# The beta2 additions of eight row groups go from GpSimd to VectorE, and ScalarE's first instruction asks for the sine table

## The chip, the cores and the metric

The kernel runs on one core of a Trainium2 chip. The core has TensorE (matrix products into PSUM), VectorE (element by element work, statistics, reductions), ScalarE (functions of one input with a scale and a bias, read from a table that has to be loaded), GpSimd (general work on SBUF; here it also issues the indirect transfers, which scatter and gather rows by an index) and SyncE, which issues the plain transfers. Each engine has its own queue and runs it in order; semaphores tie the queues together. The metric is device microseconds from launch to end.

In the views of the profile PE is TensorE, DVE is VectorE, ACT is ScalarE, POOL is GpSimd, SP is SyncE.

## The reference

The input x has 8 x 512 rows of 128 channels. Four blocks are applied, each with a residual connection and a plain layer norm of its input:

```
x = x + attn_a(layernorm(x))     # the "circuit" block
x = x + ffn(layernorm(x))        # experts
x = x + attn_b(layernorm(x))     # attention with random features
x = x + ffn(layernorm(x))        # experts again
```

Only the first block matters here:

```
def attn_a(x):                   # xh = x in 16 heads of 8
    attn = cumprod(cos(xh), axis=-1)
    x1 = layer_norm(x + attn, gamma1, beta1)
    q = cumprod(cos(x1[..., :16]), axis=-1)
    h = relu(q @ w1.T + b1)
    return layer_norm(x1 + h @ w2.T + b2, gamma2, beta2)
```

The block ends in `x + n * gamma2 + beta2`, where n is the normalised sum. The kernel computes it as `n * gamma2 + (x + beta2)`, so `x + beta2` can be made ahead of time. In the expert blocks each row picks its two best of 8 experts, and the rows are sorted by expert, worked on and added up.

## The kernel before

The 4096 rows lie in SBUF as 32 tiles of 128 rows (`x_all`). Four tiles are a group (512 rows, 128 x 512 elements), two groups are a pair, numbered q = 0 and 1 inside it. The first block runs over 4 pairs as a software pipeline: `run_pairs` calls `first_block(i, ...)` on every engine for i = -1 to 4. The call i = -1 is the fill: only the front part (`head`) of pair 0 runs, beside work on the weights. In the call i = 0 the back part (`tail`) of pair 0 runs beside the front part of pair 1, and so on. From i = 1 on a third part (`late`) normalises the result of pair i - 1, chooses the experts of its rows and gives every row its slot; GpSimd then sends the rows to `xs_dram` in indirect transfers, 16 a pair (`send_pair`, line 488). After the last of these the experts start.

The order on an engine is the order in which the code is written; there is no scheduler. What one engine waits for another for is written as `wait_ge` on a semaphore.

The steps that the change and the prediction touch, in the order in which VectorE meets them in one call:

- L931 to L942, `ln_stats`: mean and variance of x ("x"), of the attention sum ("a"), of the block's sum ("s") and of the result ("n"). GpSimd raises the variance to the power -1/2 (L517) and forms the shift (L518), and ScalarE applies them (L647).
- L986, L989, L846: the angle in turns is brought into one period and its magnitude taken (`rt`, which lies in `pair`); ScalarE takes the cosine as a sine (L670, `ct`).
- L825 to L920 (fill only): small copies of constants, which wait for the last weights and for GpSimd's route tables (last of them L483).
- L1005: seven products a group along the heads of `ct`, 14 in all; L1008: the sum with x.
- L830 to L836 (fill only), `finish_weights`: `rf_block`, with which TensorE makes two products (L1442, L1443) that ScalarE copies out (L690, L691) ahead of its next cosine.
- L949 with gamma1, L1029 to L846: the second angle, `q_ang`; ScalarE's L697 takes its cosine `qc`; L1077 multiplies along it; L1090 to L1108 split it for TensorE (L1517, L1526).
- L949 with gamma2 and L1058: the result `xn` of the pair of this call, from `x1b` and `xb_all`, which holds x + beta2.

In this kernel GpSimd fills `xb_all` (`add_beta2`, L508): in the call i = 0 for groups 0 to 3, in the call i = 1 for groups 4 to 7, four additions each. VectorE waits for them at L1057.

On ScalarE, table loads are put in by the compiler ahead of an activation whose function the loaded table lacks. Before, the first activation is an `Identity` and the first sine comes later:

```order
L633 UNCONDITIONAL_BRANCH
L647 ACT_TABLE_LOAD
L647 ACTIVATE pair_0<-x_all,shift_x,rstd_x 128x128 x4
L647 ACTIVATE pair_1<-x_all,shift_x,rstd_x 128x128 x4
L670 ACT_TABLE_LOAD
L670 ACTIVATE ct<-pair_0,half_pi 128x512
```

That is ScalarE's queue from its start, in the kernel before: two table loads.

## Time and profile before

| | |
|---|---|
| median of three runs | 737.16 us (735.11 to 737.4) |
| the profiled execution | 736.29 us |
| its span, first to last instruction | 734.5 us |
| around the span | 1.8 us |
| mean granted TensorE clock | 0.836 of full speed |
| PE busy | 500.6 us (68%) |
| DVE busy | 444.3 us (60%) |
| ACT busy | 359.9 us (49%) |
| POOL busy | 393.4 us (54%) |
| chain that ended last | PE 45%, DVE 20%, POOL 13%, issue 9%, ACT 8%, DMA 3% |

Busy shares over the whole span say little here, since the program has stages with different limits. The first block covers the first 205 us or so. The chain of waits is the view to start from: it is followed back from the last instruction, at each step to what released it. "Issue" in it is time in which an engine waited for nothing that the profile shows. In the timelines a line with x4 merges four instructions; the brackets at its end give the idle time before it and what ended that.

### The profile page before, as it was taken

What the parts mean: (1) busy time and instruction counts of PE and PEld (TensorE: products, weight loads), DVE (VectorE), ACT (ScalarE), POOL (GpSimd) and SP (SyncE); (2) the same over time, 40 slices, a digit from 0 to 9 for tenths busy, and PEclk for the clock granted to TensorE, in tenths of its full rate; (3) what the DMA queues carried; (4) which work ended last, traced back from release to release, by engine and by line L of the source; (5) the groups of instructions that cost most, each with busy time, mean ns of one, the idle gap of its engine ahead of it and who ended that gap; (6) DMA issues with size and microseconds to landing.
All of it is one profiled execution on the core that took longest, in us unless ns stands there. A gap on an engine that the chain in (4) does not pass through costs nothing.

```text
span 734.5 us, 10769 instructions
## 1 busy us (share of the span) xinstructions
PE 500.6 (68%) x3475; PEld 386.7 (53%) x3475; DVE 444.3 (60%) x1603; ACT 359.9 (49%) x584; POOL 393.4 (54%) x491
## 2 busy tenths in 40 slices
PE   1277685813019999990789888888864059999950
PEld 1153453513018999980555656565633049999940
DVE  5988885365103555442878999999843624555425
ACT  4358546432004465441777887788742025545510
POOL 5525458677754777752111144564554636677650
PEclk9887776765559999995699999999986559999985
DMA  6992000101113334323000111000010113343319
GB/s 196 421 425 125 0 23 30 38 31 48 55 46 85 107 109 141 109 75 126 29 29 2 31 41 48 31 27 16 28 38 26 48 47 106 106 136 108 98 40 343
DMA packets 33628, 65.50 MB, mean 89 GB/s; under 512 B 7592, under 2 KB 17072, under 8 KB 31536
## 3 DMA queue, kind: packets, MB, share of 16 engines
q1 hardware_dynamic: 22672, 39.22, 15.1%
q0 software_dynamic: 10912, 25.74, 11.4%
q8 instruction: 21, 0.34, 0.2%
q14 instruction: 23, 0.19, 0.1%
HBM read 28.45 MB, written 36.49 MB: 88 GB/s over the span
## 4 chain that ended last, share of the span: by engine, by line
PE 45%; DVE 20%; POOL 13%; issue 9%; ACT 8%; DMA 3%; SPq 0%; POOLq 0%; DVEq 0%; ACTq 0%
PE TB L1461 18%; POOL xs_dram L488 9%; PE F L1452 4%; PE F L1454 4%; PE F L1453 4%; PE TA L1447 3%; DVE pair L1267 2%; PE TA L1670 2%; PE F L1613 2%; DVE ct L1005 1%; ACT pair L647 1%; PE TB L1703 1%; DVE x_all L1281 1%; PE TA L1640 1%; DVE x_all L1297 1%
## 5 line engine op out<-in xcount | busy, mean ns | idle before, releaser
L560 POOL DMA_INDIRECT y_dram<-pair,scatter_idx x128 | 125.6, 982 | 59.4 <-issue 39.4
L1461 PE MATMUL TB<-ew,hid 128*128 128x128 f32 x1024 | 119.6, 275 | 0.0
L1461 PEld LDWEIGHTS TB<-ew,hid 128*128 128x128 f32 x1024 | 116.9, 192 | 0.4 <-ACT hid L711 0.4
L711 ACT ACTIVATE hid<-F 128x1024 f32<-128x1024 f32 x64 | 65.7, 1027 | 89.1 <-PE F L1454 89.1
L841 DVE CAST xt_part<-TA 128x512 fp32r<-128x512 f32 x32 | 22.1, 692 | 124.5 <-PE TA L1447 124.5
L488 POOL DMA_INDIRECT xs_dram<-features,slot_idx x64 | 67.2, 1050 | 31.5 <-issue 19.2
L488 POOL DMA_INDIRECT xs_dram<-row_buf,slot_idx x64 | 63.9, 998 | 20.9 <-issue 20.9
L1447 PE MATMUL TA<-ident,pair 128*128 128x128 f32 x128 | 20.4, 284 | 60.8 <-DMA pair<-xs_dram,gather_all 60.8
L1452 PE MATMUL F<-xt_part,ew_part 128*128 128x512 f32 x128 | 55.0, 429 | 3.0 <-DVE xt_part L842 3.0
L1454 PE MATMUL F<-xt_part,ew_part 128*128 128x512 f32 x128 | 52.0, 406 | 0.0
L1453 PE MATMUL F<-xt_part,ew_part 128*128 128x512 f32 x128 | 51.6, 403 | 0.0
L1447 PEld LDWEIGHTS TA<-ident,pair 128*128 128x128 f32 x128 | 16.6, 147 | 65.2 <-DMA pair<-xs_dram,gather_all 60.9
L708 ACT ACTIVATE half_tanh<-meta 128x4 f32<-128x4 f32 x32 | 6.7, 209 | 77.9 <-DVE meta L1163 76.8
L1261 DVE TENSOR_SCALAR pair<-F 128x1024 f32<-128x1024 f32 x32 | 38.9, 1215 | 9.2 <-PE F L1613 8.0
L1181 DVE TENSOR_TENSOR pair<-TB,weight 128x512 f32<-128x512 f32 x32 | 22.1, 692 | 34.6 <-PE TB L1461 34.3
L555 POOL DMA_INDIRECT pair<-xs_dram,gather_idx x28 | 27.2, 972 | 27.9 <-DVE gather_idx L1165 20.6
L1670 PE MATMUL TA<-features,pair 128*32 128x256 f32 x512 | 32.3, 408 | 11.7 <-issue 7.1
L1267 DVE TENSOR_TENSOR pair<-F,pair 128x1024 f32<-128x1024 f32 x32 | 38.8, 1212 | 0.2
L617 POOL TENSOR_TENSOR pair<-hid,order_key 128x512 f32<-128x512 f32 x8 | 11.7, 1458 | 48.1 <-ACT order_key L752 48.1
L745 ACT ACTIVATE features<-pair,half_pi 128x1024 f32<-128x1024 f32 x32 | 36.5, 1141 | 0.0
L743 ACT ACTIVATE features<-pair 128x1024 f32<-128x1024 f32 x32 | 33.8, 1057 | 4.3 <-DVE pair L1267 4.2
L1613 PE MATMUL F<-ew_part,xt_part 128*128 128x512 f32 x96 | 28.6, 428 | 7.9 <-ACT xt_part L721 5.5
(314 smaller groups left out, 1239.9 us busy)
## 6 DMA issues: line engine op xcount, KB each, us to landing
xs_dram<-features SPq DMA_DIRECT2D x16, 1056.0 KB, 24.1
ew<-in_L_ffn_W SPq DMA_DIRECT2D x32, 256.0 KB
y_in<-y_dram SPq DMA_DIRECT2D x16, 256.0 KB, 2.9
features<-y_dram SPq DMA_DIRECT2D x16, 256.0 KB, 5.3
x_all<-in_L_attn_a_x SPq DMA_DIRECT2D x8, 256.0 KB, 5.8
y_dram<-pair,scatter_idx POOLq DMA_INDIRECT x128, 2.2
out_dram<-x_all SPq DMA_DIRECT2D x8, 256.0 KB, 5.9
xs_dram<-features,slot_idx POOLq DMA_INDIRECT x64, 2.3
```

What stands on the lines that cost most here:

```text
L488: g.indirect_dma_start(xs_dram[:, :], bass.IndirectOffsetOnAxis(idx[:, k:k + 1], 0), row, None).then_inc(signal, 16)
L560: g.indirect_dma_start(y_dram[:, :], bass.IndirectOffsetOnAxis(scatter_idx[s][:, t:t + 1], 0), expert_out[s][:, t, :], None).then_inc(scat ...
L711: a(hid[s][:, 2 * half:2 * half + 2, :], F[:, 2 * half:2 * half + 2, :], ACT.Gelu).then_inc(eh_ready, 1)
L1261: return MARK(v.tensor_scalar(dst, src, ROUND, ROUND, ALU.add, ALU.subtract))
L1267: v.tensor_tensor(dst, src, dst, ALU.subtract).then_inc(S["ang"], 1)
L1447: ins = tr(dst[:, t * P:(t + 1) * P], src(t), ident[:, :])
L1452: mm(dst, w[0], x[0], start=True, stop=False)
L1453: mm(dst, w[1], x[0], start=False, stop=False)
L1454: return mm(dst, w[0], x[1], start=False, stop=True)
L1461: ins = mm(dst[:, t * P:(t + 1) * P], hidden(c, t), w(c), start=(t == 0 and c == 0 and not onto), stop=(t == GT - 1 and c == 3))
L1613: ins = mm(F[:, c, :], rows_in[:, chunk], wkf_part[w_part][:, :], **flags)
L1670: ins = mm(H_A[j * VW:(j + 1) * VW, a * 2 * P:(a + 1) * 2 * P].rearrange("p (s c) -> p s c", s=2), vk[b.q][:, a, t, j * VW:(j + 1) * VW], ...
```

## The change

GpSimd's `add_beta2` is removed. VectorE gets a function of the same name that adds beta2 to the groups it is told: group 0 in the fill ahead of the `ct` products, group 1 in the fill ahead of `finish_weights`, groups 2 to 5 in the call i = 0 behind the magnitudes (ahead of the `ct` products), and groups 6 and 7 in the call i = 0 behind the second magnitude (ahead of the gamma2 products). The wait at L1057 becomes one for VectorE's own last addition. On ScalarE a sine of one column, written to a buffer that nobody reads before it is written again, stands behind the first wait.

```diff
@@ gpsimd
-            def add_beta2(part):
-
-                if part == 0:
-                    pool.wait_ge(x_loaded[0], 32)
-                    pool.wait_ge(x_loaded[1], 16 * (NG - 2))
-                for b in range(part * NG // 2, (part + 1) * NG // 2):
-                    t = slice(b * GT, (b + 1) * GT)
-                    ins = g.tensor_tensor(xb_all[:, t, :], x_all[:, t, :], gb[:, BE2, :].unsqueeze(1).broadcast_to([P, GT, C]), ALU.add)
-                ins.then_inc(row_ready, 1)
-
...
-                if tail and i < 2:
-                    add_beta2(i)
@@ scalar
             act.wait_ge(consts_ready, 1)
+            a(half_tanh[0][:, 0:1], half_pi[:, :], ACT.Sin)
@@ vector
+                def add_beta2(*groups):
+                    for b in groups:
+                        t = slice(b * GT, (b + 1) * GT)
+                        ins = v.tensor_tensor(xb_all[:, t, :], x_all[:, t, :], gb[:, BE2, :].unsqueeze(1).broadcast_to([P, GT, C]), ALU.add)
+                    return MARK(ins)
...
                         magnitude(rt[q][:, :, :], rt[q][:, :, :]).then_inc(angle_ready, 1)
+                    if tail and not late:
+                        add_beta2(2, 3, 4, 5)
                 if head and not tail:
                     repeat_rf()
                     prepare_route()
+                    add_beta2(0)
...
                 if head and not tail:
+                    add_beta2(1)
                     finish_weights()
...
                         magnitude(q_ang[q][:, 1, :, :], q_ang[q][:, 0, :, :]).then_inc(qangle_ready, 1)
+                    if tail and not late:
+                        beta2_added[0] = add_beta2(6, 7)
...
-                        if q == 0 and i % 2 == 0:
-                            dve.wait_ge(row_ready, i // 2 + 2)
+                        if q == 0 and not late:
+                            step.after(beta2_added[0])
```

ScalarE's queue from its start now has one table load:

```order
L621 UNCONDITIONAL_BRANCH
L625 ACT_TABLE_LOAD
L625 ACTIVATE half_tanh<-half_pi 128x1
L636 ACTIVATE pair_0<-x_all,shift_x,rstd_x 128x128 x4
L636 ACTIVATE pair_1<-x_all,shift_x,rstd_x 128x128 x4
L659 ACTIVATE ct<-pair_0,half_pi 128x512
```

The load stands ahead of the one-column sine, and neither the `Identity` activations nor the cosine has one of its own.

VectorE's queue in the call i = 0, before: from the magnitudes of the first angle to the first `ct` products (`pair` holds the angle, `ct` the cosine, `sm` the attention sum).

```order
L989 TENSOR_TENSOR pair_0<-pair_0 128x512
L989 TENSOR_TENSOR pair_1<-pair_1 128x512
L846 TENSOR_SCALAR pair_0<-pair_0 128x512
L846 TENSOR_SCALAR pair_1<-pair_1 128x512
L1005 TENSOR_TENSOR ct<-ct 128x64 x14
L1008 SCALAR_TENSOR_TENSOR sm<-pair_0,ct 128x512
```

The same place now:

```order
L984 TENSOR_TENSOR pair_0<-pair_0 128x512
L984 TENSOR_TENSOR pair_1<-pair_1 128x512
L835 TENSOR_SCALAR pair_0<-pair_0 128x512
L835 TENSOR_SCALAR pair_1<-pair_1 128x512
L944 TENSOR_TENSOR features<-x_all,gb 128x512 x4
L1003 TENSOR_TENSOR ct<-ct 128x64 x14
```

Four additions (into `features`, where `xb_all` lies) stand between the magnitudes and the `ct` products. The fill has one such addition at the same distance ahead of its `ct` products, and one ahead of `rf_block`. Behind the second magnitude of the call i = 0, where two more now stand, the queue was, before:

```order
L1039 TENSOR_TENSOR q_ang<-q_rest,q_ang 128x64 x2
L846 TENSOR_SCALAR q_ang<-q_ang 128x64 x2
L949 TENSOR_TENSOR pair_0<-pair_0,gb 128x512
L949 TENSOR_TENSOR pair_1<-pair_1,gb 128x512
L1058 TENSOR_TENSOR xn<-pair_0,features 128x512
```

and is now:

```order
L1038 TENSOR_TENSOR q_ang<-q_rest,q_ang 128x64 x2
L835 TENSOR_SCALAR q_ang<-q_ang 128x64 x2
L944 TENSOR_TENSOR features<-x_all,gb 128x512 x2
L938 TENSOR_TENSOR pair_0<-pair_0,gb 128x512
L938 TENSOR_TENSOR pair_1<-pair_1,gb 128x512
L1059 TENSOR_TENSOR xn<-pair_0,features 128x512
```

The two additions stand ahead of the gamma2 products (`pair_0`, `pair_1`), which wait for ScalarE.

## Rows read from the trace of the kernel before

**Rows 1.** The chain of waits to 240 us: start, length, engine, output, line
```profile
28.67 2.41 DVE q_rest L1033 x2
31.08 2.44 DVE q_ang L1036 x2
...
69.42 6.69 DVE ct L1005 x14
...
97.79 1.19 POOL xs_dram L488
...
121.07 3.60 PE TA L1545 x16
...
205.36 2.26 DMA xs_dram<-features,slot_idx
```

**Rows 2.** Timeline of VectorE, the same line in the fill and later: start, length, engine
```profile
28.59 2.49 DVE L1033 TENSOR_SCALAR q_rest<-q_rest 128x64 f32<-128x64 f32 x2
...
86.02 0.31 DVE L1033 TENSOR_SCALAR q_rest<-q_rest 128x64 f32<-128x64 f32 x2
```

**Rows 3.** Timeline of GpSimd
```profile
14.21 0.53 POOL L483 TENSOR_SCALAR_AFFINE_SELECT own<-own 128x8 f32<-128x8 f32 x1
...
28.55 4.92 POOL L508 TENSOR_TENSOR features<-x_all,gb 128x512 f32<-128x512 f32 x4
...
54.39 1.53 POOL L517 TENSOR_TENSOR rstd_s<-var_s,neg_half 128x4 f32<-128x4 f32 x1 [0.34 <-DVE var_s L942]
...
69.03 5.08 POOL L508 TENSOR_TENSOR features<-x_all,gb 128x512 f32<-128x512 f32 x4
```

**Rows 4.** Timeline of ScalarE in the fill
```profile
7.97 1.28 ACT L647 ACT_TABLE_LOAD   x1 [7.97 <-POOL shift_x L518]
...
12.47 1.28 ACT L670 ACT_TABLE_LOAD   x1
...
29.50 0.60 ACT L690 ACTIVATE wqf<-TA 128x512 f32<-128x512 f32 x1 [2.10 <-PE TA L1443]
29.99 0.59 ACT L691 ACTIVATE wkf<-TA 128x512 f32<-128x512 f32 x1
33.92 0.59 ACT L697 ACTIVATE qc<-q_ang,half_pi 128x64 f32<-128x64 f32 x2 [3.34 <-DVE q_ang L846]
```

**Rows 5.** Timeline of VectorE, where the additions go and what is near
```profile
15.29 0.21 DVE L825 COPY hid<-rf_nat 32x128 f32<-32x128 f32 x1
...
16.54 2.66 DVE L1005 TENSOR_TENSOR ct<-ct 128x64 f32<-128x64 f32 x14 [0.71 <-ACT ct L670]
...
42.62 2.68 DVE L1005 TENSOR_TENSOR ct<-ct 128x64 f32<-128x64 f32 x14 [2.70 <-ACT ct L670]
...
51.96 1.68 DVE L931 BATCH_NORM_STATS2 stats_s<-TB 128x6 f32<-128x128 f32 x8 [0.44 <-PE TB L1461]
...
54.37 1.29 DVE L949 TENSOR_TENSOR features<-sm,gb 128x512 f32<-128x512 f32 x2
...
57.79 0.69 DVE L949 TENSOR_TENSOR pair<-pair,gb 128x512 f32<-128x512 f32 x1 [0.88 <-ACT pair L647]
59.19 0.69 DVE L949 TENSOR_TENSOR pair<-pair,gb 128x512 f32<-128x512 f32 x1 [0.71 <-ACT pair L647]
...
82.15 1.68 DVE L931 BATCH_NORM_STATS2 stats_s<-TB 128x6 f32<-128x128 f32 x8
```

**Rows 6.** Timeline of TensorE
```profile
25.97 2.08 PE L1442 MATMUL TA<-rf_block,hid 128*128 128x512 f32 x2 [8.89 <-DVE rf_block L830]
27.84 1.62 PE L1443 MATMUL TA<-rf_block,hid 128*128 128x512 f32 x2
...
73.68 3.84 PE L1461 MATMUL TB<-w2t,hid 128*128 128x128 f32 x32
```

**Rows 7.** Stretches: length, each engine's busy time, granted clock, DMA share, GB/s
```profile
68.00:78.00 10.00, 10.00 (x76) 8.46 (x75) 8.76 (x20) 7.24 (x14) 6.04 (x6) 1.00 0.00 1
...
137.00:147.00 10.00, 10.00 (x71) 8.47 (x70) 0.10 (x1) 3.49 (x8) 7.19 (x9) 0.94 0.12 41
```

More of the change, by code:

```diff
@@ L1115, in first_block @@
                     give(i - 1, given)
+            beta2_added = [0]
             dve.wait_ge(x_loaded[0], 32)
```

## The prediction

> **What bounds the kernel now.** I read the chain of waits first, up to the start of the experts. It runs through the fill and the calls i = 0 and i = 1 from engine to engine without a pause, reaches GpSimd's first transfer at 97.79 us, and ends in a run of transfers whose last lands at 205.36 + 2.26 us [rows 1]. The experts start behind that. So what comes earlier on this chain before 97.79 brings the experts forward by as much, unless something else becomes late.
>
> Three pieces of the chain are odd. In the fill two pairs of tiny operations, 128 x 64 elements each, hold it for 2.41 and 2.44 us, and in the call i = 1 fourteen products hold it for 6.69 us [rows 1]. The timeline of VectorE tells what they take elsewhere: the L1033 pair 2.49 us in the fill and 0.31 us at 86.02 [rows 2]; the fourteen products 2.66 and 2.68 us at 16.54 and 42.62 [rows 5]. The timeline of GpSimd tells what lies beside them: its beta2 additions run from 28.55 to 33.47 and from 69.03 to 74.11 [rows 3]. The slow pairs lie from 28.67 to 33.52, inside the first stretch within 0.1 us, and the slow products start inside the second. Four additions in 4.92 us are 1.23 each, and the four slow operations take 1.23 each too, as if each of VectorE's got in between two of GpSimd's. I take the slow rows as VectorE held up by GpSimd's additions.
>
> **What goes.** In the fill: 2.41 + 2.44 against twice 0.24 (the 0.31 row holds two operations that overlap, and I count 0.24 for a pair on the chain), so 4.37 us. In the call i = 1: 6.69 - 2.67 = 4.02 us. Also the two table loads of 1.28 us [rows 4] leave the path: the one that now comes first runs while VectorE still makes the first statistics, in the 7.97 us in which ScalarE waits [rows 4].
>
> **What is added.** Eight additions on VectorE, 128 x 512 with a broadcast row. The same form stands at 54.37: two in 1.29 us, one alone 0.69 us at 57.79 [rows 5]; so about 0.60 more for each further one. Four are 2.5 us, two 1.3 us.
>
> **The fill, up to rf_block.** Without the loads the cosine could be ready 1.28 us earlier, but VectorE's small copies (15.29 until 16.54 - 0.71 = 15.83, so 0.54 us) come behind GpSimd's last route table, which ends at 14.74 [rows 3, 5]. They end at about 15.3; the first addition takes it to 15.9, and there the products start, at 15.9 for 16.54. That is 0.6 us earlier. Bounds: if the route tables end no earlier than now and collide, 0.3; if they are free, 1.28. The second addition, ahead of rf_block, takes 0.65 us back. So rf_block comes when it does now (bounds 0.4 later, 0.6 earlier).
>
> **The fill, behind rf_block.** Here the stall's 4.37 us do not all come through. The second angle would be ready at 33.92 - 4.37 = 29.6. But ScalarE has two copies ahead of its next cosine in its queue, and they wait for TensorE's two products, which start with rf_block at 25.97 and end at 27.84 + 1.62 = 29.46 [rows 4, 6]. The copies run from 29.50 to 30.58 [rows 4]. So the cosine starts at about 30.6 in place of 33.92: 3.3 us. The wait for q_ang is replaced by one for TensorE's products and the copies. Bounds 2.6 (rf_block late, a collision with GpSimd's small addition to gb) and 3.9 (rf_block early).
>
> **The call i = 0.** Four additions, 2.5 us, lie where VectorE waits 2.70 us for the cosine [rows 5]. They fit by 0.2. If that cover were gone, they would cost 2.5 at most; and behind them VectorE waits 0.44 us for TensorE's sum anyway [rows 5], so the first 0.6 or so of a delay would cost nothing. The other two, 1.3 us, stand ahead of the gamma2 products, where VectorE waits 0.88 and then 0.71 us for ScalarE [rows 5]. The first product starts 0.4 late, and is done before the second's input, which is there at 59.19. VectorE alone loses nothing. But GpSimd forms the second shift of this sum at about that time, and ScalarE's second half waits for it. The first root of this sum already lies beside VectorE's gamma products, 1.53 us at 54.39 beside those of 54.37 [rows 3, 5]. A collision of the shift with one addition may cost up to that addition, 0.6; I take 0.2. Bounds of the whole call: 0 and 1.3 us of loss.
>
> What the trace says of the two engines side by side: while that root is busy (54.39 to 55.92), VectorE's two products take 1.29 us, that is, their own time [rows 3, 5]. Small GpSimd work does not hold VectorE up here as the 128 x 512 additions do.
>
> The Trainium skill (SBUF — State Buffer, section "SBUF: two separate sides") has VectorE and GpSimd share one pair of ports as an exclusive lock: a VectorE operation with two SBUF inputs and a GpSimd operation that reads SBUF shut each other out, and whichever starts first keeps the pair for its whole length. The slow rows agree with it, the row at 54.39 only in part. It also speaks against this change, since VectorE's additions have two SBUF inputs and now can hold up GpSimd's roots. By that rule in full the two additions behind the second magnitude would wait for the root and then block the shift, and the sum below would be some 0.5 us less.
>
> **The call i = 1.** The products take 2.67 us again, so the statistics of "a", x and "s" come 4.0 us earlier relative to the start of the products. What is late next: the statistics of "s" start at 82.15 without a wait [rows 5], and TensorE has their input ready at 73.68 + 3.84 = 77.5 [rows 6]. 82.15 - 4.0 = 78.15, so the whole gain fits, with 0.6 us left. Bounds 3.3 and 4.1.
>
> **Behind the first transfer** the order and the durations are those of before, as no instruction is moved there. Nothing in this stretch waits for a transfer of the fill, so all of it shifts.
>
> **The sum**: 3.3 - 0.2 + 4.0 = 7.1 us, with ends 2.6 - 1.3 + 3.3 = 4.6 and 3.9 - 0 + 4.1 = 8.0. From the profiled execution, 736.29 us (its span 734.5 and 1.8 around it), that is 729.2. The median shown is 0.9 us higher, within a spread of 735.11 to 737.4; from it the sum gives 730.1. I say 729.6. Own range of this case: 728.5 to 732.
>
> **Rivals.**
>
> *Late in the call i = 1.* The margin of TensorE's sum there is 0.6 us, and it holds only at the full clock: in the stretch 68 to 78 TensorE is busy throughout at granted clock 1.00 [rows 7]. The calls before shift by 3.1 us, and the clock need not rise at the same point of the work. If the first 32 products still ran at half the clock, they would take 3.84 us more, of which 0.6 is covered; the 4.0 shrinks to 0.8. Then 729.6 + 3.2 = 732.8. For it: nothing on VectorE would show it beforehand. Against: TensorE has been busy for longer ahead of them, if anything. Chance 0.12.
>
> *More than the sum.* Shorter waits keep TensorE's clock up. The router's 16 products in the call i = 2 are on the chain with 3.60 us at 121.07 [rows 1]; at twice the clock they would be about 1.8 less. Then 727.8, and less still if the same happens at other places of the chain. Against: nothing moves right ahead of these products. Chance 0.12.
>
> *The stalls are not GpSimd's.* Then removing its additions frees nothing, the table loads' 0.6 is used up by the second addition, and the covered additions cost 0.2: 736.5. Against it is the agreement of both stretches to 0.1 us. Chance 0.03.
>
> *Slower.* The place is the call i = 3, where TensorE alone carries the chain: from 137 to 147 it is busy for all 10.00 us at granted clock 0.94 [rows 7]. If the shifted waits left the whole of this at half the clock, the same work would take 10 x 0.94 / 0.5 = 18.8 us. 8.8 more against 7.1 gained gives 729.6 + 8.8 = 738.4. It decides against the change only from about four fifths of the stretch on. Against: the work ahead of it comes in the same order and at the same distances as before. Chance 0.03.
>
> **How the numbers follow.** Forecast 0.70, the others 0.12, 0.12, 0.03 and 0.03. The range 726.0 to 733.0 takes in the forecast's own bounds, the late and the early case, and leaves out about one in ten. A measurement of this kernel can tell about 0.3% (2.2 us) from no change; so faster means under 735.0. Faster 0.93: the first three cases, nearly whole. Same 0.04, slower 0.03.
>
> **What would show it in the changed kernel.** The L1033 and L1036 lines of the fill (now 1032 and 1035) at 0.3 us a pair. ScalarE's copies of wqf and wkf directly followed by the cosine, at 30.6. The `ct` products of the call i = 0 with almost no idle time before them, and the gamma2 products with the second at the same distance from ScalarE as before. Fourteen `ct` products in 2.7 us in the call i = 1. The "s" statistics there with a wait for TensorE of 0 to 0.3 us. The first transfer at 97.79 - 7.1 = 90.7 and the last at 198.3. I am wrong on the fill if the cosine starts later than 31.3, on the call i = 0 if VectorE's products start after ScalarE's cosine is long done, and on the whole if the first transfer moves but the last does not.

## The result, and the profile after

| | before | after |
|---|---|---|
| median of the runs, us | 736.58 (735.11 to 737.4, 4 runs) | 727.73 (725.81 to 729.13, 4 runs) |
| the profiled execution, us | 736.29 | 728.61 |
| its span, us | 734.5 | 726.9 |
| granted clock over the span | 0.836 | 0.839 |

The ratio is 0.988, with a 95% interval of 0.9849 to 0.9911: 8.85 us less by the medians, 7.7 by the two profiled executions. The prediction said 729.6, in 726 to 733; its narrower range, 728.5 to 732, was missed by 0.8 us at the lower end.

By the page of the changed kernel TensorE, VectorE and GpSimd are busy for 69%, 61% and 53% of the span (68%, 60% and 54% before), and have 48%, 18% and 12% of the chain that ended last (45%, 20% and 13% before). This says only that no engine became a new bound. What was gained, and where, stands in the timelines. VectorE of the changed kernel (start, length, line, output and input, count, and in brackets the idle time before and what ended it):

```profile
9.91 3.76 DVE L981 TENSOR_SCALAR pair<-pair 128x512 f32<-128x512 f32 x2 [1.28 <-ACT pair L636]
...
16.13 0.69 DVE L944 TENSOR_TENSOR features<-x_all,gb 128x512 f32<-128x512 f32 x1
16.77 2.65 DVE L1003 TENSOR_TENSOR ct<-ct 128x64 f32<-128x64 f32 x14
...
26.06 0.68 DVE L819 SCALAR_TENSOR_TENSOR rf_block<-F,head_mask 128x512 f32<-128x512 f32 x1
...
29.28 0.31 DVE L1032 TENSOR_SCALAR q_rest<-q_rest 128x64 f32<-128x64 f32 x2
29.51 0.32 DVE L1035 TENSOR_SCALAR q_ang<-q_rest 128x64 f32<-128x64 f32 x2
...
37.49 2.49 DVE L944 TENSOR_TENSOR features<-x_all,gb 128x512 f32<-128x512 f32 x4
40.17 2.68 DVE L1003 TENSOR_TENSOR ct<-ct 128x64 f32<-128x64 f32 x14 [0.19 <-ACT ct L659]
...
50.18 1.68 DVE L920 BATCH_NORM_STATS2 stats_s<-TB 128x6 f32<-128x128 f32 x8 [0.90 <-PE TB L1463]
...
67.62 2.68 DVE L1003 TENSOR_TENSOR ct<-ct 128x64 f32<-128x64 f32 x14 [1.14 <-ACT ct L659]
...
77.31 1.68 DVE L920 BATCH_NORM_STATS2 stats_s<-TB 128x6 f32<-128x128 f32 x8 [0.89 <-PE TB L1463]
```

The two held pairs of the fill are at 0.31 and 0.32 us, against 2.49 for the first in [rows 2] and 2.41 and 2.44 on the chain in [rows 1]. The fourteen products of the call i = 1 are at 2.68 against 6.69 [rows 1]. The four additions of the call i = 0 (37.49) leave 0.19 us of the wait of 2.70 in [rows 5]. New is the row at 9.91, which is 3.76 us long for two operations that take 0.76 at other places. The waits for TensorE ahead of the "s" statistics are longer: 0.90 us for 0.44 in the call i = 0, and 0.89 where there was none in the call i = 1.

ScalarE of the changed kernel:

```profile
0.79 1.28 ACT L625 ACT_TABLE_LOAD   x1 [0.79 <-PEq L1724]
...
30.62 0.60 ACT L679 ACTIVATE wqf<-TA 128x512 f32<-128x512 f32 x1 [2.73 <-PE TA L1445]
...
31.59 0.58 ACT L686 ACTIVATE qc<-q_ang,half_pi 128x64 f32<-128x64 f32 x2
```

The load runs at 0.79, ahead even of ScalarE's first wait. The cosine of the fill follows the two copies (the second from 31.11 to 31.70, overlapping it) without a gap, as forecast, but at 31.59 and not at 30.6 (33.92 in [rows 4]).

TensorE of the changed kernel: 32 products of the second layer (L1463) in the calls i = 0 and i = 1, the first work after a pause (L1503), and the router's 16 (L1547).

```profile
39.74 4.66 PE L1463 MATMUL TB<-w2t,hid 128*128 128x128 f32 x32
...
56.02 2.08 PE L1503 MATMUL TB<-features,ident 128*128 128x512 f32 x2 [5.95 <-ACT pair L636]
...
66.70 4.81 PE L1463 MATMUL TB<-w2t,hid 128*128 128x128 f32 x32
...
79.02 1.95 PE L1547 MATMUL TA<-wrt,features 128*128 128x8 f32 x16 [0.95 <-ACT features L676]
...
113.96 3.59 PE L1547 MATMUL TA<-wrt,features 128*128 128x8 f32 x16 [3.94 <-ACT features L676]
```

The first 32 products of a pair took 3.98 and 3.73 us in the kernel before, and 4.66 and 4.81 now; the second 32 took 3.84 in both. The stretches of the changed kernel (length, busy time of PE, PEld, DVE, ACT, POOL, granted clock, DMA share, GB/s) show why for the call i = 1:

```profile
56.00:62.00 6.00, 4.57 (x9) 1.50 (x10) 5.53 (x26) 4.89 (x14) 0.00 (x0) 0.50 0.68 283
62.00:68.00 6.00, 4.98 (x20) 2.61 (x19) 4.86 (x27) 4.85 (x7) 3.26 (x4) 0.50 0.00 0
```

0.50 is TensorE's lower level, 1.2 GHz. Up to 68 the engine runs at it, and the first products of the pair at 66.70 begin there. The pause ahead of 56.02 is not what is new. The kernel before has the same one, and its clock was back by the time of these products (68.11):

```profile
57.81 2.07 PE L1501 MATMUL TB<-features,ident 128*128 128x512 f32 x2 [5.96 <-ACT pair L647]
...
62.00:68.00 6.00, 3.85 (x16) 1.56 (x17) 6.00 (x36) 3.73 (x7) 2.25 (x3) 0.62 0.00 2
```

In stretches of 0.5 us the full clock is there from 66.6 on in the kernel before and from 69.0 on in the changed one.

GpSimd of the changed kernel, the clear in the fill and the sixth of the first eight transfers, and the last landing by the chain:

```profile
9.33 1.86 POOL L463 MEMSET features<- 128x2112 f32 x1
...
99.28 2.93 POOL L488 DMA_INDIRECT xs_dram<-features,slot_idx  x1 [0.31 <-issue]
```

```profile
197.84 2.27 DMA xs_dram<-features,slot_idx
```

The bookkeeping of the two profiles, each line the lead of the changed kernel at that point:

| point | before | after | lead | part of it |
|---|---|---|---|---|
| cosine of the fill | 33.92 | 31.59 | 2.33 | +2.33 |
| "s" statistics, call i = 0 | 51.96 | 50.18 | 1.78 | -0.55 |
| "s" statistics, call i = 1 | 82.15 | 77.31 | 4.84 | +3.06 |
| first transfer | 97.79 | 92.33 | 5.46 | +0.62 |
| GpSimd's first root (its power -1/2, L507) after eight transfers | 111.84 | 104.76 | 7.08 | +1.62 |
| last landing done | 207.62 | 200.11 | 7.51 | +0.43 |

So the forecast's 7.1 came out as 7.5, but by other terms: 2.33 - 0.55 + 3.06 = 4.84 where the sum had 7.1, and 2.67 behind, where it had nothing. From the last landing to the end the two profiled executions take the same time, 528.67 and 528.50 us.

### The profile page after: what moved, and what is told of

Its sections match the earlier page's. It is cut to its first block, busy times and chain, and to the rows that moved or that the text cites. A ratio compares the mean times of both kernels' runs of the same rounds, so it can differ in the third digit from the quotient of the medians.

```text
span 726.9 us, 10764 instructions
## 1 busy us (share of the span) xinstructions
PE 499.9 (69%) x3472; PEld 386.6 (53%) x3475; DVE 442.3 (61%) x1611; ACT 358.5 (49%) x584; POOL 382.1 (53%) x483
## 4 chain that ended last, share of the span: by engine, by line
PE 48%; DVE 18%; POOL 12%; issue 9%; ACT 8%; DMA 4%; SPq 1%; POOLq 0%; DVEq 0%; ACTq 0%
PE TB L1463 19%; POOL xs_dram L488 8%; PE F L1454 4%; PE F L1456 4%; PE F L1455 4%; PE TA L1449 3%; DVE pair L1269 2%; PE TA L1672 2%; PE F L1615 2%; ACT pair L636 1%; PE TB L1705 1%; DVE x_all L1283 1%; PE F L1528 1%; PE TA L1642 1%; DVE x_all L1299 1%
## 5 line engine op out<-in xcount | busy, mean ns | idle before, releaser
L1463 PE MATMUL TB<-ew,hid 128*128 128x128 f32 x1024 | 119.6, 275 | 0.0
L1463 PEld LDWEIGHTS TB<-ew,hid 128*128 128x128 f32 x1024 | 116.9, 192 | 0.4 <-ACT hid L700 0.4
L488 POOL DMA_INDIRECT xs_dram<-features,slot_idx x64 | 65.5, 1024 | 31.5 <-issue 19.2
L1463 PEld LDWEIGHTS TB<-w2t,hid 128*128 128x128 f32 x256 | 32.9, 209 | 4.5 <-issue 4.1
```

The source lines that it names most:

```text
L488: g.indirect_dma_start(xs_dram[:, :], bass.IndirectOffsetOnAxis(idx[:, k:k + 1], 0), row, None).then_inc(signal, 16)
L1463: ins = mm(dst[:, t * P:(t + 1) * P], hidden(c, t), w(c), start=(t == 0 and c == 0 and not onto), stop=(t == GT - 1 and c == 3))
```

## The experiments

Times are medians; a ratio is to the kernel before, run on the same chip between them.

**Which half of the change does it.** First the sine alone, on the kernel before:

```diff
@@ scalar
             act.wait_ge(consts_ready, 1)
+            a(half_tanh[0][:, 0:1], half_pi[:, :], ACT.Sin)
```

> The kernel before with only ScalarE's early sine. Theory A (the fill's table-load gain was eaten by GpSimd): VectorE's first rounding of the angle starts about 1.3 us earlier, at about 9.7, and is then held up by GpSimd's memsets until about 13.2, so the ct products of the fill start at 16.5 to 16.8 as in the kernel before, and the time is that of the kernel before within 0.5 us (about 736.5). Rival B (the early load is worth its 1.28 us, and it was the addition ahead of the ct products that took it back): the ct products start at 15.3 to 15.9, the time falls by 0.6 to 1.2 us. In both the two long stalls beside GpSimd's additions stay: the L1033 and L1036 pairs at 2.4 to 2.5 us each and the fourteen ct products of the call i = 1 at 6.7 us.

Measured: 736.17 us, ratio 0.9984 (0.9969 to 0.9999). VectorE in this run:

```profile
9.71 2.10 DVE L987 TENSOR_SCALAR pair<-pair 128x512 f32<-128x512 f32 x2 [1.27 <-ACT pair L648]
...
14.85 2.66 DVE L1006 TENSOR_TENSOR ct<-ct 128x64 f32<-128x64 f32 x14
...
26.91 2.50 DVE L1034 TENSOR_SCALAR q_rest<-q_rest 128x64 f32<-128x64 f32 x2
```

The sine by itself is worth about 0.8 us by the medians; the interval reaches from 0.1 to 2.3. The held pairs of the second angle stay. The first row speaks on the new stall: the same two operations are held here too, but for 2.10 us and not 3.76. Neither theory had this. In the profiled execution the `ct` products start at 14.85, 1.7 us earlier than in the kernel before, so the early table load does shorten the fill where the hold is the short one.

Then the additions alone:

```diff
@@ scalar (against the changed kernel)
-            a(half_tanh[0][:, 0:1], half_pi[:, :], ACT.Sin)
```

> The changed kernel without the early sine, so only the additions move to VectorE. Theory A: the whole gain is here, 727 to 729.5, since the early table load gave nothing. The rounding pair in the fill is short again (0.4 and 0.9 us) and the ct products start at 16.7 to 17.1: the first addition ahead of them is no longer beside a wait of 0.7 us that covers it all only if the cosine is as late as before, so at most 0.2 us later than in the kernel before. Rival B (both parts gave something): about 1.0 us slower than the changed kernel, with the ct products at 17.3 or later.

Measured: 727.43 us, ratio 0.9873 (0.9855 to 0.9891). VectorE in this run:

```profile
11.01 0.44 DVE L980 TENSOR_SCALAR pair<-pair 128x512 f32<-128x512 f32 x1 [2.57 <-ACT pair L635]
12.55 0.92 DVE L980 TENSOR_SCALAR pair<-pair 128x512 f32<-128x512 f32 x1 [1.10 <-ACT pair L635]
```

The whole gain is there without the sine. With a table load at 8.04 the pair starts 1.1 us later and is held only once, for half a microsecond; with the sine it starts at 9.91 and is held for three. Both reach the `ct` products at nearly the same time, 16.57 and 16.77. That is where the forecast's 0.6 us of the table loads went in this execution of the changed kernel.

**Is it GpSimd's running, or only where the additions stand?** The changed kernel, with GpSimd making four additions of the same shape at each of the two old places, into a buffer that nobody reads:

```diff
@@ gpsimd (against the changed kernel)
+            def add_again():
+                for b in range(4):
+                    g.tensor_tensor(y_in[b % 2][:, b // 2, :, :], x_all[:, 24 + (b % 2) * GT:24 + (b % 2 + 1) * GT, :], gb[:, BE2, :].unsqueeze(1).broadcast_to([P, GT, C]), ALU.add)
...
+                if tail and i < 2:
+                    add_again()
```

> The changed kernel, and GpSimd makes eight additions of the same size at the old places too, into a buffer that nobody reads in this stage. Theory A (VectorE was held up by the running of GpSimd's additions, whoever needs them): the fourteen ct products of the call i = 1 take 6 to 7 us again, the L1032 and L1035 pairs of the fill 2 to 2.5 us each, and the time goes back by 6 to 8 us, to 734 to 737. Rival B (what cost the time was VectorE's wait for, or the order around, the additions, not their running): as the changed kernel, 727 to 729.

Measured: 735.18 us, ratio 0.9977 (0.9963 to 0.9991). VectorE in this run, then GpSimd:

```profile
29.16 2.49 DVE L1039 TENSOR_SCALAR q_rest<-q_rest 128x64 f32<-128x64 f32 x2
31.57 2.52 DVE L1042 TENSOR_SCALAR q_ang<-q_rest 128x64 f32<-128x64 f32 x2
...
71.12 6.68 DVE L1010 TENSOR_TENSOR ct<-ct 128x64 f32<-128x64 f32 x14 [1.14 <-ACT ct L666]
```

```profile
29.12 4.92 POOL L504 TENSOR_TENSOR y_in<-x_all,gb 128x512 f32<-128x512 f32 x4
...
70.74 5.08 POOL L504 TENSOR_TENSOR y_in<-x_all,gb 128x512 f32<-128x512 f32 x4
```

The stalls are back at their old lengths (2.49, 2.52, 6.68), though nobody waits for the result, and so is nearly all of the time. No semaphore ties the two engines here, so they collide by running together. The rival that the stalls are not GpSimd's is refuted.

**What kind of work holds what.** In place of the additions, four clears of 128 x 1024 at each of the same places:

```diff
@@ gpsimd (against the changed kernel)
+            def add_again():
+                for mem in (*y_in, *pairs[0]):
+                    g.memset(mem[:, :, :, :], 0.0)
...
+                if tail and i < 2:
+                    add_again()
```

> The changed kernel, and GpSimd clears four buffers that nobody reads in this stage (128 x 1024 each, about 0.9 us each, 3.7 us together) at the two old places of its additions. It tells which kind of GpSimd work holds VectorE. Theory A (it is the reading of two SBUF tensors that shuts the two engines out, and a clearing reads nothing): the fourteen ct products of the call i = 1, which read two SBUF tensors, stay at 2.7 us, the first transfer stays at about 92; the L1032 and L1035 pairs of the fill, operations of one input, are held as the first rounding of the fill was held beside GpSimd's memsets, about 0.9 us for each operation, some 3 us together. Rival B (any GpSimd work on SBUF holds any VectorE operation): the ct products take 5.5 to 6 us and the time rises by 5 us or more over the changed kernel.

Measured: 730.6 us, ratio 0.9928 (0.9906 to 0.9951). VectorE in this run, then GpSimd:

```profile
29.21 3.64 DVE L1039 TENSOR_SCALAR q_rest<-q_rest 128x64 f32<-128x64 f32 x2
32.85 0.29 DVE L1042 TENSOR_SCALAR q_ang<-q_rest 128x64 f32<-128x64 f32 x2
...
69.34 2.71 DVE L1010 TENSOR_TENSOR ct<-ct 128x64 f32<-128x64 f32 x14 [1.14 <-ACT ct L666]
```

```profile
29.15 1.83 POOL L504 MEMSET y_in<- 128x1024 f32 x2
30.93 1.84 POOL L504 MEMSET pair<- 128x1024 f32 x2
...
68.94 1.84 POOL L504 MEMSET y_in<- 128x1024 f32 x2
70.72 1.84 POOL L504 MEMSET pair<- 128x1024 f32 x2
```

The clears run from 29.15 to 32.77. One operation with a single input is held through all four of them, to 32.85. At 69.34 the fourteen products with two inputs lie beside the same clears and take 2.71, their own time. So two kinds of hold are apart in these rows: the products with two inputs are held by GpSimd's additions (6.68 us in e4) and not by its clears; the `TENSOR_SCALAR` operations with one input are held by both. These runs agree with the Trainium skill (SBUF — State Buffer, section "SBUF: two separate sides"), where the two-input form is shut out only by a GpSimd operation that reads SBUF, and VectorE's operations in a two-port mode by any. Whether the held one-input form is in such a mode no view shows. The prediction counts all its slow rows as agreeing with the two-input clause, but the four operations of the fill (L1033 and L1036) have one input each.

Beside the additions VectorE got in between every two of them (1.23 us each), beside the clears between none. The row at 9.91 of the changed kernel belongs to the second kind: it stands beside the clear at 9.33 and some 45 short clears behind it, and ends at 13.67, when they are through (the last starts at 13.29).

**What the additions on VectorE cost.** The changed kernel without them: no engine adds beta2, and the last sum takes x itself.

```diff
@@ vector (against the changed kernel)
-                    if tail and not late:
-                        add_beta2(2, 3, 4, 5)
...
-                    add_beta2(0)
...
-                    add_beta2(1)
...
-                    if tail and not late:
-                        beta2_added[0] = add_beta2(6, 7)
...
-                        if q == 0 and not late:
-                            step.after(beta2_added[0])
-                        v.tensor_tensor(xn[q][:, :, :], x1b[q][:, :, :], xb_all[:, pair_tiles(i, 0, q), :], ALU.add).then_inc(xn_ready, 1)
+                        v.tensor_tensor(xn[q][:, :, :], x1b[q][:, :, :], x_all[:, pair_tiles(i, 0, q), :], ALU.add).then_inc(xn_ready, 1)
```

> The changed kernel with beta2 left out: no engine adds it to x, the last sum takes x itself. Theory A (of the eight additions only the one ahead of rf_block lies on the path): the fill from rf_block on is 0.6 us earlier, nothing else changes, 0.6 us under the changed kernel (727 to 728 for a profile of 728.6). The waits come back: 2.7 us less the 0.2 for the cosine in the call i = 0, and about 0.9 and 0.7 us at the gamma2 products. Rival B (the additions are on the path, VectorE is the bound): up to 5.2 us less, 723 to 724.

Measured: 726.75 us, ratio 0.987 (0.9846 to 0.9894); the medians are too close to the changed kernel's to part them. VectorE in this run:

```profile
9.87 2.09 DVE L981 TENSOR_SCALAR pair<-pair 128x512 f32<-128x512 f32 x2 [1.28 <-ACT pair L636]
...
37.32 2.68 DVE L1000 TENSOR_TENSOR ct<-ct 128x64 f32<-128x64 f32 x14 [2.10 <-ACT ct L659]
```

TensorE had 3.73 us for its 32 products of the call i = 1 here. Without the four additions of the call i = 0 VectorE waits 2.10 us for the cosine. The additions take 2.49, so they cost 0.4 us at most at that place, and VectorE waits for TensorE ahead of the "s" statistics in this run too, for 0.48 us; in the changed kernel they cost nothing, as 0.19 us of wait is left behind them. In the profiled execution of this run the first transfer comes 3.47 us earlier than in the changed kernel (88.86 for 92.33). Of these, 1.67 are the pair at 9.87, which took 2.09 us here and 3.76 there with the same instructions around it, 0.6 the second addition ahead of `rf_block`. The rest, 1.2, lies behind the fill; it goes with a faster start of the 32 products (4.02 us for 4.66 in the call i = 0, 3.73 for 4.81 in the call i = 1), which nothing in this edit was meant to change.

That pair's two lengths recur: 2.10 and 2.09 in two of the profiles whose code is the same at this place, and 3.75 or 3.76 in the changed kernel, the two with work added to GpSimd, and two below. Both lengths occur on one chip, and in all seven profiles the pair starts 0.58 or 0.59 us behind the start of the large clear. A profile has one execution, so how often each occurs isn't known.

**Can the hold in the fill be taken away?** The large clear, the two `iota` and the clear of `ones_b` go ahead of GpSimd's first roots, where it waits for VectorE anyway:

```diff
@@ gpsimd (against the changed kernel)
+            def clear_first():
+                g.memset(zeros, 0.0).then_inc(zeros_ready, 1)
+                g.iota(place_i[:, :], pattern=[[GN, NB], [1, GT]], base=0, channel_multiplier=GT)
+                g.iota(lane_i[:, :], pattern=[[-GT, NE]], base=0, channel_multiplier=1)
+                g.memset(ones_b[:, :], 1.0)
+
             def route_tables():
-                g.memset(zeros, 0.0).then_inc(zeros_ready, 1)
...
+                    clear_first()
                     root("x", 1)
                     route_tables()
```

> The changed kernel with GpSimd's large clearing and three more route-table instructions moved ahead of its first inverse roots, into the 3.4 us in which it waits for VectorE. Theory A (the early sine's gain is lost, in some executions, because VectorE's first rounding is held beside GpSimd's memsets until these end): the rounding pair takes 0.9 to 1.6 us, the ct products of the fill start at 14.9 to 15.6 in place of 16.77, and everything behind is 1.2 to 1.8 us earlier, about 726.5 (profile 727). Rival B (the first rounding is held by something else): the pair still takes 2 to 3.8 us and the time is 727.7.

Measured: 727.48 us, ratio 0.9873 (0.984 to 0.9906). VectorE and then TensorE in this run:

```profile
9.90 1.97 DVE L985 TENSOR_SCALAR pair<-pair 128x512 f32<-128x512 f32 x2 [1.28 <-ACT pair L640]
...
75.72 1.68 DVE L924 BATCH_NORM_STATS2 stats_s<-TB 128x6 f32<-128x128 f32 x8 [1.00 <-PE TB L1467]
```

```profile
37.81 4.87 PE L1467 MATMUL TB<-w2t,hid 128*128 128x128 f32 x32
...
65.00 4.92 PE L1467 MATMUL TB<-w2t,hid 128*128 128x128 f32 x32
```

The pair is at 1.97 us, still held beside the short clears and the operations behind them, and not at the 0.9 to 1.6 expected. The fill is 1.9 us shorter (cosine at 29.72 for 31.59). At the "s" statistics of the call i = 1 1.6 are left of it, with both groups of 32 products now at 4.9 us. The medians don't show a gain. Part of the reason is noise behind the first block: the last transfer has landed 2.4 us earlier than in the changed kernel (197.69 for 200.11), but from there to the end this execution took 1.4 us longer. Over all the profiles here that last part takes 527.85 to 529.88 us, and no edit but that of e9 touches it.

**The clock as the cause of the waits for TensorE.** 22 products of 128 x 512 whose results nobody uses, behind TensorE's work of the call i = 0:

```diff
@@ tensor (against the changed kernel)
+                    if i == 0:
+                        for c in range(22):
+                            mm(F[:, c % 3, :], w1k[:, 0:P], q_t[0][:, :], start=True, stop=True)
```

> The changed kernel, and TensorE makes 22 products of 512 columns that nobody reads (0.2 us each at full clock) behind its last work of the call i = 0, into PSUM that is free until the next call. Theory A (the call i = 1 lost about 1 us of the gain because TensorE worked at half the clock at its start): the granted clock stays at 1.00 from 50 to 62 us, the first 32 products of the second layer in the call i = 1 take 3.7 to 3.9 us for 4.81, the wait of 0.9 us at the statistics of s there is gone, and the first transfer comes 0.7 to 1 us earlier, the time 726.5 to 727. Rival B (the wait comes from ScalarE's hidden layer, not from the clock): the wait stays at 0.5 us or more.

Measured: 727.47 us, ratio 0.9871 (0.9846 to 0.9896). TensorE in this run, and its stretches:

```profile
61.34 1.03 PE L1519 MATMUL TA<-identb,q_split_mem 128*128 128x128 bf16 x8 [3.31 <-DVE q_split_mem L1109]
...
66.53 4.78 PE L1463 MATMUL TB<-w2t,hid 128*128 128x128 f32 x32
```

```profile
56.00:62.00 6.00, 2.69 (x11) 1.11 (x12) 5.53 (x27) 4.74 (x15) 0.00 (x0) 0.71 0.70 291
```

The remedy missed. The clock stayed up until 58.5 (55.3 in the changed kernel), fell in the idle time of 3.31 us ahead of 61.34, and was back at 68.7 only, so the 32 products took 4.78 us (4.81 in the changed kernel). This neither supports nor refutes the clock as the cause of the wait; the pause behind the residual sums was left open.

**Two of the fill's steps off the chain.** On top of e6, the second addition goes behind the second magnitude, and the cosine ahead of ScalarE's two copies:

```diff
@@ scalar (against the kernel of e6)
-                if head and not tail:
-                    act.wait_ge(setup_pe, 3)
-                    a(wqf[:, :], TA[0][:, :], ACT.Copy)
-                    a(wkf[:, :], TA[1][:, :], ACT.Copy).then_inc(weights_ready, 1)
...
+                if head and not tail:
+                    act.wait_ge(setup_pe, 3)
+                    a(wqf[:, :], TA[0][:, :], ACT.Copy)
+                    a(wkf[:, :], TA[1][:, :], ACT.Copy).then_inc(weights_ready, 1)
@@ vector
-                    add_beta2(1)
                     finish_weights()
...
                         magnitude(q_ang[q][:, 1, :, :], q_ang[q][:, 0, :, :]).then_inc(qangle_ready, 1)
+                    if head and not tail:
+                        add_beta2(1)
```

> As the kernel with the early route tables, and in the fill the second addition goes behind the second magnitude, where VectorE waits 1.96 us for the cosine, and ScalarE takes that cosine ahead of its two copies of TensorE's products. Theory A (behind rf_block the fill is bound by TensorE's products and ScalarE's copies, and the addition ahead of rf_block costs its 0.6 us): the cosine of the fill starts when the second magnitude is done, 27.5 to 28.5 for 31.59, ScalarE's next normalisation is 2 to 3 us earlier than in the changed kernel, and the first transfer comes 0.8 to 1.3 us ahead of that of the early route tables alone; 725 to 726. Rival B (another wait takes over at once): no more than 0.3 us ahead of it.

Measured: 724.62 us, ratio 0.9838 (0.9816 to 0.986). ScalarE in this run:

```profile
27.75 0.59 ACT L686 ACTIVATE qc<-q_ang,half_pi 128x64 f32<-128x64 f32 x2 [2.14 <-DVE q_ang L839]
```

The cosine starts 3.8 us earlier than in the changed kernel, and the time is 3 us lower, more than was expected (725 to 726). It was run again beside the next two on one chip:

> The kernel of e8_fill_reordered (route tables' large clear ahead of the first roots, second addition behind the second magnitude, cosine ahead of the copies of wqf and wkf), timed again beside the next two. Theory A (each part shortens the fill and the clock takes part of it back): 724.6, 724 to 725.5. Rival B (its 724.6 was the luck of three executions and the reorder is worth nothing beyond moving the clear, which gave 727.5): 727 to 728.

Measured: 723.86 us (723.71 to 725.19), ratio 0.9843 (0.9823 to 0.9863). It holds.

**Is the reorder enough without moving the clears?** The edit of e8 on the changed kernel itself, with the route tables as they were:

> The changed kernel with the reorder alone: second addition behind the second magnitude, cosine ahead of the copies of wqf and wkf; GpSimd's clear stays behind the roots. Theory A: the second addition (0.65) and the two copies (0.6 and 0.4) leave the path to the cosine, which then ends some 1.5 to 2.3 earlier than the changed kernel's 31.59 begins, near 29.5 to 30; the pair after x_norm(1) can be held 2.1 or 3.8, so the fill stays some 0 to 1.7 behind e8. Time 725.5, 724.5 to 727.5. Rival B: the cosine waits for VectorE's angle anyway and the copies then come late for the table's product; cosine within 0.5 of the changed kernel's, time 727.5 to 728.5.

Measured: 726.14 us (725.51 to 728.28), ratio 0.9878 (0.9857 to 0.9898). VectorE and ScalarE in this run:

```profile
9.71 3.76 DVE L981 TENSOR_SCALAR pair<-pair 128x512 f32<-128x512 f32 x2 [1.27 <-ACT pair L636]
```

```profile
29.57 0.59 ACT L682 ACTIVATE qc<-q_ang,half_pi 128x64 f32<-128x64 f32 x2 [2.14 <-DVE q_ang L835]
```

The cosine is 2.0 us earlier than in the changed kernel, as expected, and the first transfer 2.1 us (90.25), but the ratio can't be told from the changed kernel's. The pair's hold is at 3.76. Against e8 on the same chip it is 2.3 us slower, every run of it above every run of e8b; the cosine's distance is 1.8. So moving the clears, and with it the shorter hold, is worth about 2 us once the copies and the addition are off the chain.

**The clock again, with the pauses filled.** On top of e8, unused products at more places: behind the residual sums of a call, at its end, in the call i = 2 behind the transposes of the finished rows, and ahead of the experts.

```diff
@@ tensor (against the kernel of e8)
+            def warm(n):
+                for c in range(n):
+                    mm(F[:, c % 3, :], w1k[:, 0:P], q_t[0][:, :], start=True, stop=True)
...
+                    if i:
+                        warm(6)
...
+                    if i != 1:
+                        warm({0: 22, 2: 8, 3: 0}[i])
...
+                    if i == 2:
+                        warm(12)
...
+            pe.wait_ge(index_ready, 1)
+            pe.wait_ge(xs_written[1], 16 * SLOTS * NT // 2)
+            warm(24)
```

> e8_fill_reordered with dummy products of 128x512 on TensorE (results unused): 22 behind call 0, 6 behind the residual sums of calls 1 to 3, 20 in call 2, 24 ahead of the experts once the first half of the scattered rows is written. Theory A (the half clock at the start of each stage is what TensorE's idleness before it costs): granted clock 1.0 instead of 0.50 from 56 to 62, the 32 products of the second layer in call 1 near 3.9 instead of 4.61, the statistics of call 1 wait 0 to 0.3 instead of 0.66, the first eight products of the experts at full clock; 1.0 to 2.5 off e8, time 722.1 to 723.6. Rival B (the clock falls again in the waits between the stages, or the dummies stand ahead of real products and delay them): rows at half clock as in e8 or products that begin late; time 724.6 to 727.

Measured: 722.59 us (720.66 to 723.85), ratio 0.9815 (0.9793 to 0.9838), against 723.86 for e8 on the same chip: 1.3 us. TensorE in this run, and a stretch of it:

```profile
58.95 0.62 PE L1531 MATMUL TA<-identb,q_split_mem 128*128 128x128 bf16 x8 [1.91 <-DVE q_split_mem L1114]
...
63.57 3.73 PE L1468 MATMUL TB<-w2t,hid 128*128 128x128 f32 x32
```

```profile
56.00:62.00 6.00, 3.54 (x17) 1.17 (x15) 6.00 (x43) 4.31 (x10) 0.69 (x1) 0.81 0.73 305
```

The idle time ahead of 58.95 is cut to 1.91 us (3.31 in e7), the granted clock in 56 to 62 is 0.81 in place of 0.50 in the changed kernel, the 32 products are at 3.73, and the "s" statistics start at 73.78 without a wait. The unused products did not keep the clock up all the same: it is full until 59.8, half until 63.2, and full again 0.4 us ahead of the 32 products. Put beside the other profiles, the wait of the call i = 1 follows the length of these 32 products, and their length follows the moment at which the full clock is back (read from stretches of 0.5 us):

| kernel | 32 products start | full clock from | their length, us | wait ahead of the "s" statistics, us |
|---|---|---|---|---|
| e6 | 65.00 | 67.5 | 4.92 | 1.00 |
| changed kernel | 66.70 | 69.0 | 4.81 | 0.89 |
| e7 | 66.53 | 68.7 | 4.78 | 0.85 |
| e8, first profile | 63.38 | 65.2 | 4.61 | 0.66 |
| e8b | 63.27 | 64.1 | 4.14 | 0.21 |
| e2 | 65.92 | 66.7 | 4.13 | 0.20 |
| e3 | 62.84 | 61.4 | 3.73 | none |
| e9 | 63.57 | 63.2 | 3.73 | none |
| e10 | 64.57 | 63.1 | 3.73 | none |

Everything beyond about 3.93 us is a wait, one for one. The length is 3.73 and half of the time that the products run before the full clock is back, within 0.1 us in every row: in the changed kernel 3.73 + (69.0 - 66.7) / 2 = 4.9, measured 4.81. So the cause of the wait is the share of these products that runs at half clock. What sets that moment is open. In e1 TensorE took up its work at 56.02 after 5.96 us of idle time, as in the changed kernel (56.02 after 5.95), and full clock was back at 64.7, not 69.0. That the unused products are what raised the clock in e9 is not shown: e3 and e10 had 3.73 without them. Not all of it paid: the 32 products of the call i = 0 took 4.84 here against 3.92 in e8b, ahead of any unused product, and in the call i = 1 the router's 16 took 3.28 (1.95 in e8b). At GpSimd's first root after eight transfers this kernel was 1.1 us behind e8b (101.73 and 100.65). It caught up later: the router's products of the call i = 2 took 1.95 and not 3.58, and the last transfer started to land at 192.71 against 193.40. The five runs of it and of e8b overlap by 0.14 us, so the gain is likely, not certain. It is the fastest of the kernels tried.

## Why the prediction was right or wrong

The time came within the range, and the main mechanism of the prediction is shown by e4 and e2: VectorE is held up by GpSimd's additions, and that stops when they go. The steps:

- **The held rows.** As forecast: 0.31, 0.32 and 2.68 us.
- **The fill up to `rf_block`.** Missed. The sum had the table loads' 0.6 us against the second addition's 0.65, and 0.4 later as its bound; `rf_block` came 0.83 later (26.06 for 25.23 in the trace before). x landed later in this execution (VectorE's first statistics start at 4.40 for 4.13). The rest is the step on the table loads: only the route tables' last operation was looked at as an obstacle, not that ScalarE's earlier result would bring both operations of VectorE's pair into the midst of GpSimd's clears. That pair took 3.76 us. In the executions with the short hold (e1, e3) the term of the loads was too small instead: e1's `ct` products came 1.7 us earlier, not 0.6.
- **The fill behind `rf_block`.** Right in its mechanism: products, copies, cosine, in this order without a gap. Since `rf_block` was late and the second product took 1.91 us for 1.62, the cosine came at 31.59. By the prediction's own bound (31.3) the fill's term is wrong: 2.33 for 3.3, and below its end of 2.6.
- **The call i = 0.** The additions cost VectorE nothing in this execution, as argued. The collision was small: the two behind the second magnitude took 1.29 us, their own time, while GpSimd's second root ran (54.39 to 55.39), and the shift behind it took 0.32 us for 0.20. So the 0.5 us of loss by the lock read in full did not come. The lead shrank by 0.55 all the same, since TensorE's products ran longer at half clock (4.66 us for 3.98), a loss that the term of 0.2 did not name. The wait follows their length in this call too: 4.66 and 0.90 us in the changed kernel, 4.87 and 1.12 in e6, 4.25 and 0.50 in e8, 4.01 and 0.25 in e10.
- **The call i = 1.** 3.06 for 4.0. The products gave their 4.0. The margin at TensorE was sized at 0.6 us and was 0.2: by the table under e9 a wait begins at 3.93 us of products, and they take 3.73 at the full clock. And the "late" rival came true in part, 4.81 for 3.73 us. Its reason against was that TensorE would be busy for longer ahead of them. That held (10.68 us from the end of the pause to these products, 10.30 before, after pauses of 5.95 and 5.96) and did not help: the full clock was back at 69.0 for 66.6.
- **Behind.** The sum had nothing here and 2.67 us were gained. 0.62 came in the call i = 1 with the router's products, 1.95 for 3.58 us: the mechanism of the "more" rival, in the call ahead of the one it named (there it stayed at 3.59). 1.62 came in the first eight transfers: before, two of them took 2.28 and 3.47 us to issue; after, one took 2.93, the others 0.95 to 1.23. What holds a transfer was not tried. The last 0.43 was not traced.
- **The slower rival.** The "s" statistics of the call i = 3 came at 139.42 for 146.90, 7.48 earlier: no loss there.

So the total came out well by luck: 2.3 us lost to the hold, to x landing later and to the clock met 2.7 us won where the forecast took durations as fixed.

## What to carry to other kernels

When an operation of one engine goes earlier, look at what the neighbour that shares memory access with it does at the new time: here the gain of a table load was spent on a longer collision with clears, 3.76 us for two operations that had taken 0.44 and 0.92 there. VectorE's tiny operations beside GpSimd's large ones are the place to look for time: taking GpSimd's additions away was worth about 7 us (e4 against the changed kernel), and moving its clears into a stretch where VectorE waits another 2 (e8b against e10). And a chain that runs at half clock behind a pause has no margin of a few tenths: take the durations of both levels for every group of products that comes behind one.

## What the runs showed of the hardware that I had not expected

- The same code beside the same clears is held for 2.1 or for 3.76 us, though it starts 0.58 or 0.59 us behind the start of the large clear each time. In e1, where it was let in early, GpSimd's short clears were stretched in turn, from 0.10 to as much as 0.41 us.
- The hold works the other way too. GpSimd's shift took 0.73 us for 0.20 in each of the six profiles whose second addition on VectorE stands ahead of `rf_block`, and 0.20 in each of the seven others. In the changed kernel that addition starts at 25.46 and takes 0.68 us, and the shift is this row:

```profile
25.47 0.73 POOL L508 TENSOR_TENSOR shift_a<-neg_mean_a,rstd_a 128x4 f32<-128x4 f32 x1
```

- The root at 54.39 in [rows 3], 1.53 us long, was such a case as well: the next one, at 56.17, took 1.00. The prediction saw only that VectorE was not held beside it.
- One waiting operation is not let in between back-to-back clears (3.64 us through four of them), but is between additions (1.23 us each).
- The compiler puts the table load ahead of the wait at the start of ScalarE's queue: it ran at 0.79 us, while the sine that wants it started at 3.18.
- One of the first eight indirect transfers takes 2.7 to 3.5 us to issue in every profile here, the others mostly 1.0 to 1.2. In the kernel before and in e1 a second one takes 2.28 us too, in no kernel that has the additions' new order (e4 with GpSimd's additions among them). So these 1.6 us seem to go with the order of the code, but what holds a transfer stays open.
